# Clamps, feed-forward copies and the layer-norm shift on ScalarE, and the exponentials of the local attention taken pair by pair

**Trace summary.** How to read it: one execution, slowest core, us unless ns; L and a number is a source line. 1 busy time by engine, 2 the same in 40 slices (tenths; PEclk the granted TensorE clock), 3 DMA queues, 4 the chain that set the end, 5 groups by cost and what they waited for, 6 DMA issues and landing times. The chain is left out here.

```text
span 1588.0 us, 54268 instructions; the slowest of 8 cores (1575.2 to 1588.0 us)
## 1 busy us (share of the span) xinstructions
PE 1225.5 (77%) x22822; PEld 904.1 (57%) x22822; DVE 1256.9 (79%) x3092; ACT 874.0 (55%) x1774; POOL 697.0 (44%) x678
## 2 busy tenths in 40 slices
PE   4145888988888889888745788888788887888875
PEld 2034666666666667666422565656466665666553
DVE  4578898989898988742246999998899999999971
ACT  4245555555575656642122566666566666666662
POOL 0325666667676766661002444443333334333320
PEclk9566787777797889987575899999999989999996
DMA  2200000000000000000203000210210030210000
GB/s 52 59 1 1 4 4 4 4 4 4 4 4 4 4 4 4 4 4 4 71 0 100 25 28 28 92 34 27 78 48 28 15 98 28 86 39 28 15 28 20
DMA packets 23364, 43.18 MB, mean 27 GB/s; under 512 B 4849, under 2 KB 15537, under 8 KB 22354
## 3 DMA queue, kind: packets, MB, share of 16 engines
q1 hardware_dynamic: 23122, 39.71, 8.5%
HBM read 22.27 MB, written 0.26 MB: 14 GB/s over the span
## 5 line engine op out<-in xcount | busy, mean ns | idle before, releaser
L2004 PE MATMUL ps<-layer_wqkv,xs 128*128 128x512 f32 x392 | 194.9, 621 | 21.7 <-POOL xs L1963 12.0
L1451 DVE TENSOR_TENSOR_SCAN ps<-small_consts,ps 128x64 f32<-128x64 f32 x512 | 150.0, 293 | 22.9 <-DVE rc_resets L1405 0.9
L538 POOL TENSOR_TENSOR rc_state_decayed<-rc_state,rc_p 128x256 f32<-128x256 f32 x128 | 91.4, 714 | 94.8 <-DVE rc_state L1466 93.5
L2054 PE MATMUL ps<-kt,qt 128*64 128x64 f32 x2048 | 86.8, 248 | 56.1 <-ACT kt L2176 56.1
L1988 POOL TENSOR_TENSOR pr<-pr,rs 128x1024 f32<-128x1024 f32 x32 | 60.9, 1902 | 148.8 <-DVE rs L2330 148.8
L1961 POOL COPY xs<-xa 64x160 f32<-64x160 f32 x33 | 10.2, 309 | 261.7 <-PE ps L2004 195.0
L1438 DVE TENSOR_TENSOR ps<-rc_thresholds,ps 128x60 f32<-128x60 f32 x512 | 112.9, 221 | 10.5
L2054 PEld LDWEIGHTS ps<-kt,qt 128*64 128x64 f32 x2048 | 78.5, 160 | 72.1 <-issue 72.1
L2004 PEld LDWEIGHTS ps<-layer_wqkv,xs 128*128 128x128 f32 x392 | 70.3, 197 | 79.5 <-issue 77.2
L2198 ACT ACTIVATE pt<-ps 64x512 f32<-64x512 f32 x128 | 75.7, 591 | 66.6 <-PE ps L2066 64.7
L2150 ACT ACTIVATE squares<-ps 128x1024 f32<-128x1024 f32 x65 | 66.3, 1020 | 44.8 <-PE ps L2004 44.7
(11 more groups left out here) (320 smaller groups left out, 3597.6 us busy)
## 6 DMA issues: line engine op xcount, KB each, us to landing
vs<-vs SPq DMA_DIRECT2D x33, 384.0 KB, 3.5
layer_wqkv<-in_wqkv SPq DMA_DIRECT2D x6, 1536.0 KB, 8.7
vs<-vs SPq DMA_DIRECT2D x32, 128.0 KB, 3.4
layer_wo_pairs<-in_wo SPq DMA_DIRECT2D x6, 512.0 KB, 8.8
layer_w<-in_w SPq DMA_DIRECT2D x6, 341.0 KB, 7.3
layer_w<-in_w SPq DMA_DIRECT2D x6, 192.0 KB, 6.1
x_stream<-in_x SPq DMA_DIRECT2D x4, 256.0 KB, 7.9
gate_wff<-in_L_attn_Wff SPq DMA_DIRECT2D x3, 256.0 KB, 3.6
```

The costliest lines, as they stand in the source:

```text
L538: return pool.tensor_tensor(out, x, y, ALU.mult)
L1451: dve.tensor_tensor_scan(links[:, to:to + SCAN], s.ratios, links[:, link(k):link(k) + SCAN], 0.0, ALU.mult, ALU.add).then_inc(q["resets"], 1)
L2004: ins = pe.matmul(ps[:, bank0 + m, :], xs[:, j % 2, HALO:HALO + TILE], wqkv[:, l % 2, col + 512 * m:col + 512 * m + 512], start=True, stop ...
L2054: ins = pe.matmul(ps[HALF[k], S0 + f, 64 * m:64 * m + 64], qt[:, m, n, :], kt[:, m, WIN * n:WIN * n + 2 * WIN], start=True, stop=True)
```

**Old kernel.**

- time, median of 3 runs: 1590.27 us (1589.22 to 1592.18)
- the profiled execution: 1589.84 us; span of its slowest core 1588.0 us
- granted TensorE clock, share of full, the eight cores: 0.839 to 0.850
- 840 to 1560 us: PE, DVE, ACT, POOL busy: 583.0, 632.3, 451.0, 264.1 us of 720
- one woven step, 1203.0 to 1227.1: PE, DVE, ACT busy: 19.8, 22.0, 17.2 us
- the next, plain step, 1227.1 to 1247.2: PE, DVE, ACT busy: 16.2, 18.3, 10.9 us
- DVE: maximum subtracted, L2322: x64, mean 692 ns
- DVE: row sum, L2329: x32, mean 1209 ns
- DVE: clamp of the square sums, L2306: x65, mean 798 ns
- DVE: layer-norm scale and shift, L2364: x16, mean 1951 ns
- DVE: first feed-forward copy, L2345: x16, mean 1095 ns
- ACT: norms L2154, L2155, L2156: x33 each, 226, 229, 229 ns
- ACT: key halo L2170; squares L2150; queries L2164; keys L2176; values L2183: 492; 1020; 1018 (two calls a tile); 1023; 1022 ns

**Computes.**

```python
q = l2norm(q) * qs; k = l2norm(k) * ksc      # t / maximum(norm(t), 1e-12)
q = q * cos * scale + rotate_half(q) * sin * scale
k = k * cos * inv + rotate_half(k) * sin * inv
# a window of 32 queries looks at its own 32 keys and the 32 before them
sim = einsum('bhwie,bhwje->bhwij', bq, bk2) * QK_SCALE
sim = where((it < jb) | (it > jb + w) | (jb == -1), -finfo.max, sim)
out = einsum('bhwij,bhwje->bhwie', softmax(sim, -1), bv2)
x = x + out @ Wo

mu = x.mean(-1); var = ((x - mu) ** 2).mean(-1)
xn = (x - mu) / sqrt(var + 1e-05) * g + bln
hg = xn @ W1 + b1; a, gate = split(hg, 2, -1)
x = x + a * gelu(gate) @ W2 + b2
# each layer's input has half of its channels shifted by one token (shift_tokens)
```

**Modification.**

- The sums of squares are no longer clamped by a VectorE call. ScalarE applies a Relu with a small negative bias, and the logarithm adds the floor back. A third ScalarE call, the multiplication by 1024, becomes the bias of the exponential. The square-sum semaphore counts only tiles that attend for the queries.
- The factor 8 of the scores goes into the query tables. The masked scores are stored with their sign turned, the row maximum becomes a minimum of these, and no VectorE call subtracts it. ScalarE's exponential takes it as a bias. A bias is one number per partition, so each half is now eight calls of 64 columns, where there was one of 512; each also accumulates its row sum, and VectorE's sum over the exponentials goes.
- The two copies into the feed-forward buffer, and the layer norm's final scale and shift, are ScalarE calls. The copies stand in ScalarE's order after the second exponential half and ahead of the squares; the shift stands after the two calls for the standard deviation.

```diff
...
@@ -95,15 +95,16 @@
     scale = base[None, :] ** power[:, None]
     sign = np.where(np.arange(DH) < DH // 2, -1.0, 1.0)
     cos, sin = np.cos(freqs), np.sin(freqs)
-    tabs = np.stack([cos * scale, sin * scale * sign, cos / scale, sin / scale * sign], axis=1)
+    root = DH ** 0.5
+    tabs = np.stack([cos * scale * root, sin * scale * sign * root, cos / scale, sin / scale * sign], axis=1)
     tabs = tabs.reshape(NT, TILE, 4 * DH).transpose(1, 0, 2).astype(np.float32)
 
     i = np.arange(TILE) % WIN
     j = np.arange(WIN)
-    inside = np.concatenate([np.where(j[None, :] >= i[:, None], 0.0, NEG),
-                             np.where(j[None, :] <= i[:, None], 0.0, NEG)], axis=1)
+    inside = np.concatenate([np.where(j[None, :] >= i[:, None], 0.0, FAR),
+                             np.where(j[None, :] <= i[:, None], 0.0, FAR)], axis=1)
     starting = inside.copy()
-    starting[:WIN, :WIN] = NEG
+    starting[:WIN, :WIN] = FAR
     tile_starts = [int(position[TILE * t]) for t in range(NT)]
     masks = np.stack([starting if p0 == 0 else inside for p0 in tile_starts], axis=1).astype(np.float32)
 
...
@@ -1896,6 +1897,9 @@
         mx = sb("mx", [P, 2, PAIRS])
         pr = sb("pr", [P, PAIRS, 2, 2 * WIN])
         rs = sb("rs", [P, 2 * PAIRS])
+        se = sb("exp_sums", [P, 2 * PAIRS])
+        biases = sb("norm_biases", [P, 3])
+        bias_of = {"floor": biases[:, 0:1], "floor20": biases[:, 1:2], "ten_octaves": biases[:, 2:3]}
 
         pt = sb("pt", [P, PAIRS, 4, 2, WIN])
         ot = sb("ot", [P, PAIRS, TILE])
...
@@ -1915,6 +1919,8 @@
         def past(eng, name, n):
             if n > 0:
                 eng.wait_ge(q[name], n)
+
+        ssq_to = lambda j, k: before(j + 1) + j + 1 if k else before(j + 1) + max(j, 0)
 
         def tile(step, j, *more):
             if 0 <= j < N:
...
@@ -2145,15 +2151,16 @@
                     if k == 0 and not ATTENDS[j]:
                         return
                     done, n = (("q_mm", before(j)), ("k_mm", j))[k]
-                    past(act, "ssq", 2 * j - 1 + k)
+                    past(act, "ssq", ssq_to(j - 1, k))
                     act.wait_ge(q[done], n + 1)
                     act.activation(sq[:, k, :], two(QK0), ACT.Square).then_inc(q[("q_squared", "k_squared")[k]], 1)
 
                 def norms(j):
-                    act.wait_ge(q["ssq"], 2 * j + 2)
-                    own(act.activation(rn[:], rn[:], ACT.Ln, scale=2.0 ** 20))
-                    own(act.activation(rn[:], rn[:], ACT.Exp, scale=-0.5))
-                    act.activation(rn[:], rn[:], ACT.Copy, scale=2.0 ** 10).then_inc(q["rnorm"], 1)
+                    act.wait_ge(q["ssq"], ssq_to(j, 1))
+                    r = rn[:, 0 if ATTENDS[j] else HEADS:2 * HEADS]
+                    own(act.activation(r, r, ACT.Relu, bias=bias_of["floor"]))
+                    own(act.activation(r, r, ACT.Ln, scale=2.0 ** 20, bias=bias_of["floor20"]))
+                    act.activation(r, r, ACT.Exp, scale=-0.5, bias=bias_of["ten_octaves"]).then_inc(q["rnorm"], 1)
 
                 def turned_q(j):
                     if not ATTENDS[j]:
...
@@ -2187,7 +2194,10 @@
                         return
                     past(act, "pt_mm", 2 * before(j))
                     act.wait_ge(q["smax"], 2 * before(j) + f + 1)
-                    act.activation(pr[:, :, f, :], s1[:, f, :, :], ACT.Exp, scale=DH ** 0.5).then_inc(q["exp"], 1)
+                    for m in range(PAIRS):
+                        ins = act.activation(pr[:, m, f, :], s1[:, f, m, :], ACT.Exp, scale=-1.0, bias=mx[:, f, m:m + 1],
+                                             accum_out=se[:, 2 * m + f:2 * m + f + 1])
+                    ins.then_inc(q["exp"], 1)
 
                 def turned_p(j, h):
                     if not ATTENDS[j]:
...
@@ -2207,6 +2217,27 @@
                     act.activation(ot[:].rearrange("p m (f k i) -> p k m f i", f=2, k=2)[:, k],
                                    ps[:, O0 + k, :].rearrange("p (m f i) -> p m f i", f=2, i=WIN), ACT.Copy)\
                        .then_inc(q["o_in"], 1)
+
+                def ff_values(p):
+                    l, lo, hi, last = PARTS[p]
+                    n, x0 = width(p), XPAD + lo
+                    act.wait_ge(q["xb_ready"], before(last + 1))
+                    past(act, "xa_ready", p)
+                    act.activation(fs[0:64, p % 2, 0:n], xb[0:64, x0:x0 + n], ACT.Copy)
+                    first = 0
+                    if lo == LEAD:
+                        first = 1
+                        act.activation(fs[64:128, p % 2, 0:1], xb[64:128, x0 - 1:x0], ACT.Copy,
+                                       scale=cols[64:128, LEAD // TILE:LEAD // TILE + 1])
+                    act.activation(fs[64:128, p % 2, first:n], xb[64:128, x0 - 1 + first:x0 - 1 + n], ACT.Copy)\
+                       .then_inc(q["fs_ready"], 1)
+
+                def ff_shift(p):
+                    n, vec = width(p), vecs[:, PARTS[p][0] % 2]
+                    act.wait_ge(s.ff_w_in[PARTS[p][0] % 2], (PARTS[p][0] // 2 + 1) * 48)
+                    act.wait_ge(q["scaled"], p + 1)
+                    act.activation(fs[:, p % 2, 0:n], fs[:, p % 2, 0:n], ACT.Identity, scale=vec[:, 0:1], bias=vec[:, 1:2])\
+                       .then_inc(q["xn_ready"], 1)
 
                 def ff_squares(p):
                     act.wait_ge(q["centered"], p + 1)
...
@@ -2234,11 +2265,13 @@
                 act.preload_act_table_set(LN_EXP)
                 for i in range(-2, N + 1):
                     tile(softmax, i, 1)
+                    ff(ff_values, i)
                     tile(squares, i + 2, 0)
                     ff(ff_squares, i)
                     tile(turned_q, i + 1)
                     tile(turned_k, i + 1)
                     ff(ff_rstd, i)
+                    ff(ff_shift, i)
                     tile(turned_p, i, 1)
                     ff(ff_gelu, i, 0)
                     tile(turned_p, i, 0)
...
@@ -2299,18 +2332,16 @@
                     past(dve, "rotq", before(j))
                     dst = rn[:, HEADS * k:HEADS * k + HEADS]
                     if k == 0 and not ATTENDS[j]:
-                        dve.tensor_scalar(dst, rn[:, HEADS:2 * HEADS], 1e-24, None, ALU.max).then_inc(q["ssq"], 1)
                         return
                     dve.wait_ge(q[("q_squared", "k_squared")[k]], (before(j), j)[k] + 1)
-                    own(dve.tensor_reduce(dst, heads(sq[:, k, :]), AX_X, ALU.add))
-                    dve.tensor_scalar(dst, dst, 1e-24, None, ALU.max).then_inc(q["ssq"], 1)
+                    dve.tensor_reduce(dst, heads(sq[:, k, :]), AX_X, ALU.add).then_inc(q["ssq"], 1)
 
                 def masked(j, f):
                     if ATTENDS[j]:
                         past(dve, "exp", 2 * before(j) - 1 + f)
                         dve.wait_ge(q["sim"], 2 * before(j) + f + 1)
-                        dve.tensor_tensor(s1[:, f], ps[:, S0 + f, :].rearrange("p (m j) -> p m j", j=64),
-                                          masks[:, PLACE[j][1], f, :].unsqueeze(1).broadcast_to([P, PAIRS, 64]), ALU.add)\
+                        dve.tensor_tensor(s1[:, f], masks[:, PLACE[j][1], f, :].unsqueeze(1).broadcast_to([P, PAIRS, 64]),
+                                          ps[:, S0 + f, :].rearrange("p (m j) -> p m j", j=64), ALU.subtract)\
                            .then_inc(q["s1_in"], 1)
 
                 def from_maximum(j):
...
@@ -2318,16 +2349,13 @@
                         return
                     for f in range(2):
                         dve.wait_ge(q["s1_in"], 2 * before(j) + f + 1)
-                        own(dve.tensor_reduce(mx[:, f, :], s1[:, f], AX_X, ALU.max))
-                        dve.tensor_tensor(s1[:, f], s1[:, f], mx[:, f, :].unsqueeze(2).broadcast_to([P, PAIRS, 64]),
-                                          ALU.subtract).then_inc(q["smax"], 1)
+                        dve.tensor_reduce(mx[:, f, :], s1[:, f], AX_X, ALU.min).then_inc(q["smax"], 1)
 
                 def sums(j):
                     if ATTENDS[j]:
                         dve.wait_ge(q["exp"], 2 * before(j) + 2)
                         past(dve, "p_ready", before(j))
-                        own(dve.tensor_reduce(rs[:], pr[:].rearrange("p m f j -> p (m f) j"), AX_X, ALU.add))
-                        dve.reciprocal(rs[:], rs[:]).then_inc(q["sums"], 1)
+                        dve.reciprocal(rs[:], se[:]).then_inc(q["sums"], 1)
 
                 def add_output(j):
                     if ATTENDS[j]:
...
@@ -2337,19 +2365,6 @@
                         dve.tensor_tensor(xb[:, x0:x0 + TILE], xa[:, x0:x0 + TILE], ps[:, O0, 0:TILE], ALU.add)\
                            .then_inc(q["xb_ready"], 1)
 
-                def ff_values(p):
-                    l, lo, hi, last = PARTS[p]
-                    n, x0 = width(p), XPAD + lo
-                    dve.wait_ge(q["xb_ready"], before(last + 1))
-                    past(dve, "xa_ready", p)
```

(23 more changed lines are left out.)

**Estimate beforehand.** ScalarE's in-order stretch from value copy to key copy was taken to bound the windowed stage: 3.4 us more per tile over 32 attending tiles, about 110 us on top of the time before. Forecast 1690 us, range 1615 to 1750.

**After the run.** The edit cost 6.4% of the run time.

| | before | after |
|---|---|---|
| median | 1591.22 us (1589.22 to 1593.29, 4 runs) | 1693.76 us (1692.98 to 1694.60, 4 runs) |
| ratio | | 1.0644, 95% interval 1.0626 to 1.0663 |
| span of the profiled core | 1588.0 us | 1692.2 us (core 5) |
| granted TensorE clock, eight cores | 0.839 to 0.850 | 0.806 to 0.829 |
| windowed stage: DVE busy | 632.3 of 720 us | 458.8 of 820 us |

The kernel is 6.4% slower, 102.5 us.

What follows compares the result with a forecast made beforehand.

Steps and rivals of the forecast that it cites:

- Its own steps: Whole kernel: 3.4 us more per tile over 32 attending tiles, about 110 us in all.
- The reason it gave: ScalarE's in-order stretch, value copy to end of key copy: 3.1 us longer in a plain tile, nearly all on the path.
- the price of one exponential: ScalarE's 64-column calls: 0.26 us plus an estimated 0.18 us read-out, so eight cost 3.5 us.
- The row for a 68-column call: Profile row for ScalarE: a 68-column call takes 0.26 us, so eight exponentials cost at least 2.1 us.
- the 2.35 us scale-and-shift: Feed-forward layer norm on VectorE: claimed as the longest VectorE piece of the chain, 2.35 us.
- at 0.26 us per exponential: Both kinds of tile with cheaper exponentials: 0.3 and 1.2 us more, 25 us in all.
- The plain stretch before: ScalarE, value copy to end of key copy, tile without a feed-forward part, before the change: 10.2 us.
- The three norm calls: ScalarE's norms within the plain tile's stretch: 0.7 us together.
- The woven stretch: ScalarE's stretch with feed-forward copies and centred square: about 14.7 us, so the keys end 4.8 us later.
- TensorE's work outside the stretch: TensorE's second half of a tile: about 12 us of back-to-back work, gaining nothing from a freer VectorE.
- slack behind VectorE's shift in woven steps: Woven tile: slack until the shift ended at 1214.96, so about 3.8 us of the 4.8 us shows.
- The prediction's way to a faster kernel: Exponential at most 0.26 us, VectorE's shift and copy off the woven chain: 1556 us; chance of faster 0.07.

**Why the prediction was right, and which of its terms were not.**

The prediction was 1690 us, the measured time 1693.76 us. (Its own steps add up to 110 us, 1700 us in all; nothing is said of the ten that were taken off.) The reason it gave was the one that acts: the per-pair exponentials lengthen ScalarE's in-order stretch from the value copy to the key copy, which the next products wait for.

**Main cause.** It is the sixteen exponential calls. With them alone taken back to two whole calls a tile, the kernel took 1567.3 us, 126 us less than the changed kernel and 1.4% less than the kernel before; with them alone added to the kernel before, it took 1655.3 us, 67 us more than that kernel. Two calls of 0.62 us have become sixteen that repeat every 0.33 us, 5.3 us for 1.24, in a stretch that in 15 of the 16 plain steps (those with no feed-forward part) no longer contains any wait and lasts 11.57 to 11.60 us, where it had a mean of 9.19. Before, 2.1 us of that mean were ScalarE's waits, and they took up about half of the 4.1 us that the exponentials grew by; the mean of the stretch rose by 2.25 us.

**The place, not the sum of the work.** The prediction held that ScalarE counts because that stretch is on the path, although the engine is not full. ScalarE was busy for 75% of the stage after. With eight of the calls moved, in each plain step, from behind the value copy to where ScalarE waited for TensorE, and nothing else changed, the kernel took 1657.54 us, 36 us less. They had opened the stretch of the step that follows, mostly a woven one (with a feed-forward part), which went from 14.10 to 11.20 us.

**The step that missed: the price of one exponential.** It was put at 0.44 us (0.26 for a 64-column call and 0.18 for the read-out, one after the other). Call and read-out last 0.34 and 0.19 us, but they overlap each other and the next call, and the pair repeats every 0.33 us; with no accumulation, every 0.25. Eight calls took 2.7 us, not 3.5. This term was 1.7 us a step too large, some 54 us over 32 steps. The row for a 68-column call that it started from has no bias tile. The Trainium skill, "ScalarE: Activation LUTs", section "What ACT_TABLE_LOAD costs", gives a call with a bias pointer about 280 ns and 0.833 ns per column, with about 93 ns of overlap between calls; for 64 columns that is an estimate of 333 ns each and 240 ns apart. This case's traces agree: without accumulation the calls last 335 ns and start 0.25 us apart.

**Two slips.** The prediction took the 2.35 us scale-and-shift for VectorE's longest piece on the chain of the kernel before, from 1200 to 1250 us. The scaling of the queries is longer there, 3.04 us, beside GpSimd's addition of the key parts (1226.89 to 1229.24 us):

```profile
1227.29 3.04 DVE qr L2281
```

And at 0.26 us per exponential its sums give 1.0 us for a woven step, not 1.2, so about 21 us in all and not 25. Neither enters the 110 us of the forecast.

**What made up for it.** Four smaller terms lay on the other side:
- The plain stretch before was read from one step, 10.2 us; the mean over 16 plain steps is 9.19 us.
- The three norm calls were taken at 0.23 us each; with biases from a tile they take 0.31 to 0.32 us, and their part of the stretch grew by about 0.3 us.
- The woven stretch, summed at 14.7 us, measured 14.10 in the mean and 14.6 to 14.8 in most steps with 256 columns, although its exponentials were 1.7 us cheaper. In the woven step at 1299.9 us ScalarE stood idle for 0.72 and 0.89 us in it. TensorE's in-order queue has the feed-forward sum ahead of the turning of the queries, and that sum now waited for copies which ScalarE made after both exponential halves (77.8 us of waits in 16 parts). In that step the wait was 5.00 us, and behind it TensorE's granted clock was 0.50, so the turning of the queries took 1.91 us where it took 1.07 before. That lengthens ScalarE's idle time too. With the copies alone back on VectorE the kernel took 1667.45 us, 26 us less (32 by the ratios to the kernel before).
- TensorE's work outside the stretch was held constant, but for 1.0 us of slack behind VectorE's shift in woven steps. In plain steps the rest grew from 10.15 to 10.90 us, at a mean granted clock of 0.81 against 0.89; in woven steps it fell from 12.89 to 12.00 us, close to that slack.

The step lengths so came out near the forecast: 3.00 us for a plain step (forecast 3.1) and 3.25 for a woven one (3.8). Part of that agreement is luck, since a term half as large as the whole loss was cancelled by others.

**What VectorE gave back.** The prediction's way to a faster kernel was that the pieces taken off VectorE, above all the slow shift and the copy, come off the chain. They do, when ScalarE has room: with the exponentials left whole, the same moves of clamps, copies and shift gave 1567.3 us against 1588.4. Beside the new exponentials the same moves cost 38 us (1693.76 against 1655.3 with the exponentials alone; 36 by the ratios to the kernel before). The sign of one half of the change depends on the other half.

**The row sum.** The accumulated sum saves VectorE a call of 1.2 us a tile and costs ScalarE sixteen times 0.08 us, which is about as much, but on the engine that sets the pace. Without it the kernel took 1647.62 us, 46 us less.

**What to carry to other kernels.**

Before moving work to an engine with a low busy share, cut the trace at two of its own calls that the next stage waits for, and ask over many steps, not one, how much of that stretch is waiting; only the waiting is room. A call that is split so that its bias can be a number per partition costs a fixed part each time, and belongs where that engine waits. A piece that feeds another engine's in-order queue should stand ahead of long independent work, and two moves that share one stretch should be timed apart and together.

**What the runs showed of the hardware that was not expected.**

An accumulating call on ScalarE is two instructions in the trace, 0.34 and 0.19 us, but they cost 0.33 us together, 0.08 more than the call alone. The read-out was foreseen as a cost in full, and is less than half of that.

TensorE's clock turned part of its waiting into slower work. The timelines show TensorE in a plain step of the kernel before and then of the kernel after, both from the first similarities on.

```profile
945.83 1.15 PE L2054 MATMUL ps<-kt,qt 128*64 128x64 f32 x32 [2.21 <-ACT kt L2176]
946.91 0.66 PE L2066 MATMUL ps<-small_consts,pr 128*128 128x128 f32 x4
947.50 1.15 PE L2054 MATMUL ps<-kt,qt 128*64 128x64 f32 x32
```

```profile
956.45 1.98 PE L2060 MATMUL ps<-kt,qt 128*64 128x64 f32 x32 [3.52 <-ACT kt L2183]
958.35 1.12 PE L2072 MATMUL ps<-small_consts,pr 128*128 128x128 f32 x4
959.40 1.16 PE L2060 MATMUL ps<-kt,qt 128*64 128x64 f32 x32
```

```profile
945.70:954.90 9.20, 9.07 (x146) 6.53 (x147) 9.10 (x12) 4.58 (x7) 3.12 (x3) 1.00 0.01 2
```

```profile
956.30:966.80 10.50, 10.36 (x146) 7.61 (x147) 5.92 (x9) 4.59 (x8) 1.90 (x1) 0.85 0.01 2
```

After 2.21 us of waiting the same 32 products took 1.15 us; after 3.52 us they took 1.98, at a granted clock of 0.50 (956.30 to 958.50 us), the lower level of 1.2 GHz. The last two lines are busy times by window (PE, PE loads, DVE, ACT, POOL), with the mean granted clock behind them: 1.00 before and 0.85 after. The stretch took 1.3 us more with the same number of products (10.5 against 9.2 us). A wait of the same 2.2 us had the lower clock behind it in another plain step before (0.55 from 1234.74 to 1236.90 us), so the length of one wait does not decide it, and what does is left open here. In the woven step after that is told of above, the turning of the queries came behind a wait of 5.00 us, broken only by the feed-forward sum, and ran at a granted clock of 0.50 (1308.30 to 1313.30 us). In a woven step before the granted clock was 1.00 there (1205.50 to 1209.90 us). TensorE, after and then before:

```profile
1308.37 1.22 PE L2103 MATMUL ps<-ff_values,ones 128*128 128x256 f32 x2 [5.00 <-ACT ff_values L2232]
...
1309.38 1.91 PE L2035 MATMUL ps<-small_consts,qr 128*128 128x128 f32 x8
```

```profile
1205.53 0.70 PE L2097 MATMUL ps<-ff_values,ones 128*128 128x256 f32 x2 [0.80 <-DVE ff_values L2349]
...
1206.88 1.07 PE L2029 MATMUL ps<-small_consts,qr 128*128 128x128 f32 x8 [0.65 <-DVE qr L2281]
```

VectorE's scale-and-shift took 2.24 to 2.34 us in the 13 calls of the kernel before that ran beside GpSimd's addition of the query parts, and 0.41 us in the four that did not. In the kernel with the exponentials alone changed none of the 17 ran beside it, and the mean was 0.39 us. In a step of the kernel before:

```profile
1212.25 2.54 POOL L1978 TENSOR_TENSOR qr<-qr,q_parts 128x1024 f32<-128x1024 f32 x1
...
1212.61 2.33 DVE L2364 TENSOR_SCALAR ff_values<-ff_values,layer_vectors 128x256 f32<-128x256 f32 x1
```

The Trainium skill, "SBUF — State Buffer", section "Who interferes with whom", says that VectorE in one of its two-port modes, which a `tensor_scalar` can enter, shares a port pair with GpSimd, and that whoever issues second is blocked for the whole instruction. The rows fit that: GpSimd's addition was first and ended at 1214.79 us, the scale-and-shift 0.15 us behind it. No run here varied the overlap alone.
